# Turned up-products in a routed feed-forward: each tile's expert weights copied by ScalarE into a ring

## The chip, the cores and the metric

The kernel runs on one core of one Trainium2 chip. The metric is the device time of one execution in microseconds (us), as the median of a few runs.

## The reference, cut to what matters

The input is 4 sequences of 1024 tokens of width 128, all in float32. Two blocks follow one another, each with a residual connection.

```
x = x + attention(layernorm(x))      # causal; scores over 1024 features / sqrt(1024)
x = x + experts(layernorm(x))

def experts(x):                                   # E = 8 experts, K = 2, D = 128, H = 256
    scores = softmax(x @ gate_w.T)
    top_scores, sel = top_k(scores, 2)            # two experts for each token
    # tokens sorted by expert, then for the rows of each expert e
    y = (silu(xe @ w1[e]) * (xe @ w3[e])) @ w2[e] # 128 -> 256 (twice) -> 128
    out[token] += y * score                       # two rows come back for each token
```

## The kernel before, in words

A tile is 128 rows. The attention part works through 32 tiles of queries in "slots" (`s` from -3 to 39 in the code), two sequences at a time, so that a tile with many blocks of keys follows one with as many. For each tile TensorE (PE) forms scores, VectorE (DVE) takes the maximum, ScalarE (ACT) the exponential, PE turns the probabilities and multiplies them with the values (`weigh`), and DVE adds the residual and the second layernorm. GpSimd (POOL) works out the power -1/2 for both layernorms (`rstd_1`, `rstd_2`).

Routing follows 4 to 5 slots behind in groups of 4 tiles. Every token's normalised row is scattered twice by POOL, by indirect DMA, into `expert_rows` in HBM, sorted by expert (`scatter`, 64 of them). DVE works out a list of 72 routed tiles: which 128 rows (`row0`) and which expert (`wcol`, a column offset) each has. The list has two parts: the first 32 tiles can run when 5 of the 8 groups are scattered, the rest when all are.

The routed part runs over these 72 tiles in groups of 8 (`LANES`). The first group (`m` = 0) is interleaved with the last slots of routing, the second (`m` = 1) is written out, and the rest run in hardware loops (`Fori`), each engine with its own. For a tile `t`:

- SyncE (SP) loads the 128 rows into `xt` once the rows of tile `t - 8` have been weighted (`load`).
- PE turns `xt` (`turn_x`, two tiles ahead), DVE copies the result out of PSUM in two parts, a rounded one `xTh` and the rest `xTl` (`out_x`, `rest_x`).
- PE forms both up products at once, 512 columns wide, as three matmuls (`up`): the activations stand still and the weights `W13` of the tile's expert move through, at an address that comes from a register. The weights too stand in two parts, rounded and rest.
- ACT takes silu of the first 256 columns, DVE multiplies it with the other 256 (`gated`), PE turns the result (`turn_g`, one tile behind), ACT copies it out (`out_g`, to `gTs`), PE multiplies by `w2` (`down`, two tiles behind; again at an address from a register).
- DVE scales by the router's score (`weighted`, to `ysb`), and POOL stores the 128 rows by indirect DMA into `choice_rows` (`store`, 72 of them). `ysb` has 16 places.

At the start of each group of 8, PE reads 12 column offsets from `wcol` into its registers (`weights_of`). POOL splits the weights in the first 8 slots: for each expert a cast to the rounded type and a subtraction for the rest (`split`), from a raw buffer that SP fills two experts ahead.

From tile 57 on, SP puts the first fetches of the final sum between its loads of `xt` (`after_load`): at tile 57 it waits until the first 48 stores have landed, and issues `fetch(0)` before it goes on to the load of tile 58. DVE adds these rows from tile 55 on (`ADD_AT`). When the last store has landed, SP fetches the other three chunks, DVE adds them and ACT writes the output.

Of the kernel before, what the change touches and what calls it, by code (L numbers as in the profile page):

```python
# [62 lines left out]
PARTS = 2  # L63
WIDE = H // P * D
UP = PARTS * 2 * H // WIDE
LIST0 = 4
# [23 lines left out]
def build(nc, x, w_q, w_k, w_v, w_o, gate_w, w1, w2, w3, out):  # L90
    f32, bf16 = mybir.dt.float32, mybir.dt.bfloat16
    f32r = mybir.dt.float32r
# [8 lines left out]
    with ctx:  # L101
# [11 lines left out]

        W13 = sb("W13", [P, E * PARTS * 2 * H], f32r)
        W13e = W13[:, :].rearrange("p (e s h) -> p e s h", e=E, s=PARTS)
        w2_sb = sb("w2_sb", [P, E * H // P * D])
# [47 lines left out]
        row0, wcol = sb("row0", [1, NT], i32), sb("wcol", [1, LIST0 + NT], i32)  # L164
# [8 lines left out]
        w13_raw = ysb[:, 0:2 * 2 * H // D, :].rearrange("p (z a) d -> p z (a d)", z=2)  # L173
# [10 lines left out]
        raw_in, split_hi, split_lo = [sem("raw_in0"), sem("raw_in1")], sem("split_hi"), sem("split_lo")  # L184
# [18 lines left out]
        xTh_rdy = sem("xTh_rdy")  # L203
        xT_mm, xT_rdy, h_mm, sil_rdy, g_rdy = sem("xT_mm"), sem("xT_rdy"), sem("h_mm"), sem("sil_rdy"), sem("g_rdy")
        gT_mm, gT_rdy, y_mm, y_rdy = sem("gT_mm"), sem("gT_rdy"), sem("y_mm"), sem("y_rdy")
# [3 lines left out]
        N_CONST, N_PADS, M_TILES = 6, 11 + K * N_DESTS, NT // LANES  # L209
# [63 lines left out]
        def _(sp):  # L273
# [99 lines left out]
        def _(pool):  # L373
# [40 lines left out]
            def routing_constants():  # L414
# [10 lines left out]
                nc.gpsimd.memset(wcol[:, 0:LIST0].bitcast(f32), 0.0).then_inc(pads_rdy, 1)  # L425
# [22 lines left out]
            def split(e):  # L448

                pool.wait_ge(raw_in[e % 2], 32 * (e // 2 + 1))  # L450
                nc.gpsimd.tensor_copy(W13e[:, e, 0, :], w13_raw[:, e % 2, :]).then_inc(split_hi, 1)
                pool.wait_ge(split_hi, e + 1)
                nc.gpsimd.tensor_tensor(W13e[:, e, 1, :], w13_raw[:, e % 2, :], W13e[:, e, 0, :].bitcast(f32),
                                        ALU.subtract).then_inc(split_lo, 1)

# [7 lines left out]
            for s in range(LAST_SLOT + 1):  # L463
# [8 lines left out]
                if s < E:  # L472
                    split(s)
# [14 lines left out]
                if s >= FIRST_STORE:  # L488
                    store(0, s - FIRST_STORE)
                elif waiting and s > N_TILES:  # L490
                    pool.wait_ge(gT_rdy, s - N_TILES)
                    scatter(*waiting.pop(0))
# [14 lines left out]
        def _(pe):  # L507
# [123 lines left out]
            def up(m, j, w):  # L631

                t = m * LANES + j
                pe.wait_ge(xT_rdy, t + 1)

                hi, lo = W13[:, ds(w * UP, 2 * H)], W13[:, ds(w * UP + 2 * H, 2 * H)]
# [4 lines left out]
            def turn_g(m, j):  # L641

                t = m * LANES + j
                pe.wait_ge(g_rdy, t + 1)
                for c in range(H // P):
                    i = nc.tensor.transpose(bank[4 + j % 2][:, c * P:(c + 1) * P], g[:, j % 2, c * P:(c + 1) * P],  # L646
                                            identf[:, :])
                i.then_inc(gT_mm, 1)

            def down(m, j, w):  # L650
                t = m * LANES + j
                pe.wait_ge(gT_rdy, t + 1)
                if isinstance(m, int) and m == 0:

                    wait(pe, y_rdy, t)
                    if t == 0:
                        pe.wait_ge(x1_rdy, N_TILES)

                for c in range(H // P):
                    i = mm(product_bank(m, j)[:, 0:D], gTs[:, j % 2, c * P:(c + 1) * P],  # L660
                           w2_sb[:, ds(w + c * D, D)],
# [3 lines left out]
            def weights_of(m):  # L665

                _, w = nc.values_load_multi_w_load_instructions(
                    wcol[0:1, ds(m * LANES, LIST0 + LANES)], engines=[pe.engine], min_val=0,
                    max_val=(E - 1) * WIDE, skip_runtime_bounds_check_because=IN_RANGE)
                return w  # L670

            def step(m, j, w):
# [3 lines left out]
                up(m, j, w[LIST0 + j])  # L676
# [4 lines left out]
                if not static or t >= 1:  # L681
                    turn_g(m + (j - 1) // LANES, (j - 1) % LANES)
                if not static or t >= 2:
                    down(m + (j - 2) // LANES, (j - 2) % LANES, w[LIST0 + j - 2])
# [18 lines left out]
            pe.wait_ge(list_rdy, 1)  # L703
            w = weights_of(0)
# [479 lines left out]
```

## Time and profile before

| what | us |
|---|---|
| median of 3 runs | 277.76 |
| lowest, highest | 276.79, 278.87 |
| the profiled execution: its own time | 277.55 |
| its span, first to last instruction | 275.7 |

| engine | busy us | share of the span |
|---|---|---|
| PE (matmul) | 236.3 | 86% |
| PEld (weight load) | 196.0 | 71% |
| DVE | 212.3 | 77% |
| POOL | 180.4 | 65% |
| ACT | 127.3 | 46% |

The profile records one execution. The attention part lies between about 20 and 138 us of the span, the routed part between 138 and 261 us, the final sum behind that. Records of float32 matmuls come in pairs: one 128x128 product is two weight loads and two matmuls (144 products of `weigh` are 288 records), while a turn is one of each. The times of PE's records overlap, so what a matmul costs in a stream is the distance from one start to the next.

### The profile page before, as it was taken

To read this page: it belongs to the slowest core of one execution; us is meant where nothing else is said; L and a number is where in the kernel's file an instruction comes from. 1 tells how busy PE (TensorE), PEld (TensorE's weight loads), DVE (VectorE), ACT (ScalarE), POOL (GpSimd) and SP (SyncE) were. 2 spreads that over 40 slices of the span, in tenths; PEclk is the share of its full clock that TensorE was granted. 3 is DMA by queue.
4 is the path that set the end of the run, shared out by engine and by line. 5 is a ranking of instruction groups with operands and counts; after the bars stand their busy time and mean duration, and the time that the engine had idled before them with its cause. 6 is when DMAs were issued, how large, how long until landed. Compare 5 with 4: busy or idle time off the path is not lost.

```text
span 275.7 us, 5993 instructions
## 1 busy us (share of the span) xinstructions
PE 236.3 (86%) x1619; PEld 196.0 (71%) x1620; DVE 212.3 (77%) x944; ACT 127.3 (46%) x347; POOL 180.4 (65%) x230
## 2 busy tenths in 40 slices
PE   0879898999999999999878998989999999989700
PEld 0866676887887787878846686878787887878500
DVE  1449999787669989986677899878787878989514
ACT  1126654656536566555537343544444544544300
POOL 2568985776738888838517777777777756565710
PEclk9999999999999999999999999999999999999955
DMA  6992250101101111105002333453332325678256
GB/s 211 329 294 81 78 156 2 50 29 32 49 2 50 39 51 40 51 11 130 31 0 72 97 89 91 106 148 117 92 101 87 101 82 180 208 211 247 87 167 194
DMA packets 31145, 28.94 MB, mean 105 GB/s; under 512 B 4360, under 2 KB 25872, under 8 KB 31120
## 3 DMA queue, kind: packets, MB, share of 16 engines
q1 hardware_dynamic: 25168, 18.81, 24.9%
q0 software_dynamic: 4352, 9.05, 9.1%
q10 hardware_dynamic: 1600, 0.79, 1.0%
q8 instruction: 11, 0.18, 0.3%
q14 instruction: 14, 0.11, 0.1%
HBM read 16.40 MB, written 12.22 MB: 104 GB/s over the span
## 4 chain that ended last, share of the span: by engine, by line
PE 68%; DVE 16%; DMA 4%; issue 4%; ACT 3%; POOL 2%; SPq 1%; POOLq 0%; DVEq 0%
PE weighed L598 10%; PE scores L545 9%; PE scores L637 6%; PE scores L639 5%; PE scores L638 5%; PE weighed L660 5%; PE turned L572 5%; PE turned L646 5%; PE mixed L660 4%; PE mixed L559 2%; PE scores L629 2%; DVE xn L833 2%; DVE X L1140 2%; DMA TL<-L_attn_w_k 2%; PE mixed L560 2%
## 5 line engine op out<-in xcount | busy, mean ns | idle before, releaser
L444 POOL DMA_INDIRECT choice_rows<-ysb,ydest x72 | 69.4, 965 | 29.3 <-issue 20.9
L435 POOL DMA_INDIRECT expert_rows<-rows,slots x64 | 63.3, 989 | 29.3 <-issue 14.8
L769 ACT ACTIVATE sil<-scores 128x256 f32<-128x256 f32 x72 | 27.7, 385 | 64.2 <-PE scores L639 63.4
L637 PE MATMUL scores<-W,xTh 128*128 x72 | 34.6, 480 | 5.3 <-issue 2.9
L598 PE MATMUL weighed<-TL,PT 128*128 128x128 f32 x288 | 37.9, 277 | 0.6 <-DVE X L849 0.6
L545 PE MATMUL scores<-XX,TL 128*128 128x512 f32 (+3 forms) x96 | 36.7, 491 | 0.8 <-ACT TL L749 0.7
L598 PEld LDWEIGHTS weighed<-TL,PT 128*128 128x128 f32 x288 | 34.7, 192 | 0.8 <-issue 0.8
L1019 DVE CAST xTh<-scores 128x128 fp32r<-128x128 f32 x72 | 20.7, 287 | 16.7 <-PE scores L629 16.5
L749 ACT ACTIVATE TL<-mixed 128x264 f32<-128x264 f32 (+2 forms) x38 | 13.6, 357 | 43.0 <-PE mixed L562 37.4
L1029 DVE TENSOR_TENSOR g<-sil,scores 128x256 f32<-128x256 f32 x72 | 30.0, 416 | 3.1 <-ACT sil L769 2.4
L646 PE MATMUL turned<-identf,g 128*128 128x128 f32 x144 | 27.9, 275 | 2.2 <-DVE g L1029 2.2
L838 DVE TENSOR_REDUCE negmax<-scores 128x1 f32<-128x128 f32 (+7 forms) x32 | 23.7, 742 | 7.5 <-PE scores L546 7.2
L774 ACT ACTIVATE gTs<-turned 128x256 f32<-128x256 f32 x72 | 27.7, 385 | 2.9 <-PE turned L646 2.8
L639 PE MATMUL scores<-W,xTl 128*128 x72 | 28.5, 395 | 0.0
L638 PE MATMUL scores<-W,xTh 128*128 x72 | 28.2, 392 | 0.0
L388 POOL TENSOR_TENSOR rstd<-ve,halves 128x1 f32<-128x1 f32 x32 | 18.8, 586 | 10.5 <-DVE ve L862 10.1
L660 PE MATMUL weighed<-w_sb,gTs 128*128 x160 | 24.6, 276 | 0.3 <-ACT gTs L774 0.2
L646 PEld LDWEIGHTS turned<-identf,g 128*128 128x128 f32 x144 | 17.5, 140 | 10.2 <-DVE g L1029 4.4
L763 ACT ACTIVATE Pr<-scores,negmax 128x128 f32<-128x128 f32 (+7 forms) x32 | 23.8, 743 | 1.0 <-DVE negmax L838 0.9
L757 ACT ACTIVATE PT<-turned 128x512 f32<-128x512 f32 (+3 forms) x48 | 21.8, 488 | 2.4 <-PE turned L572 0.6
L545 PEld LDWEIGHTS scores<-XX,TL 128*128 128x128 f32 x96 | 16.1, 194 | 9.1 <-issue 7.6
L572 PE MATMUL turned<-identf,Pr 128*128 128x128 f32 x144 | 21.9, 279 | 0.0
(138 smaller groups left out, 516.5 us busy)
## 6 DMA issues: line engine op xcount, KB each, us to landing
xt<-expert_rows SPq DMA_DIRECT2D x72, 66.0 KB, 1.9
XX<-choice_rows SPq DMA_DIRECT2D x16, 256.0 KB, 3.1
ysb<-L_ffn_w SPq DMA_DIRECT2D x16, 128.0 KB, 2.3
choice_rows<-ysb,ydest POOLq DMA_INDIRECT x72, 2.3
X<-L_attn_in_features SPq DMA_DIRECT2D x2, 512.0 KB, 9.1
expert_rows<-rows,slots POOLq DMA_INDIRECT x64, 2.4
out<-X SPq DMA_DIRECT2D x4, 256.0 KB
expert_rows<-padrows SPq DMA_DIRECT2D x1, 528.0 KB
```

Of the source, the lines that this page charges most:

```text
L435: nc.gpsimd.indirect_dma_start(xs, bass.IndirectOffsetOnAxis(ap=slots[:, u, k:k + 1], axis=0), rows[:, u % ROWS_RING, k, :], None).then_in ...
L444: nc.gpsimd.indirect_dma_start(yb, bass.IndirectOffsetOnAxis(ap=ydest[:, q:q + 1], axis=0), ysb[:, q, :], None).then_inc(y_out[q], 16)
L545: mm(pS[u % 2][:, c:c + n * P], TL[:, u, 0:P], keys, start=True, stop=c + 512 < w)
L572: i = nc.tensor.transpose(pT[n % 2][:, kt % 4 * P:(kt % 4 + 1) * P], Pr[:, u % 2, kt * P:(kt + 1) * P], identf[:, :])
L598: i = mm(pO[:, 0:D], PT[:, u % 2, kt * P:(kt + 1) * P], TL[:, keys_of(u)[0] + PAIR * kt, P:2 * P], start=kt == 0, stop=kt == blocks(u) - 1)
L637: mm(bank[2 + j % 2], xTh[:, j % 2, :], hi, start=True, stop=False)
L638: mm(bank[2 + j % 2], xTh[:, j % 2, :], lo, start=False, stop=False)
L639: mm(bank[2 + j % 2], xTl[:, j % 2, :], hi, start=False, stop=True).then_inc(h_mm, 1)
L646: i = nc.tensor.transpose(bank[4 + j % 2][:, c * P:(c + 1) * P], g[:, j % 2, c * P:(c + 1) * P], identf[:, :])
L660: i = mm(product_bank(m, j)[:, 0:D], gTs[:, j % 2, c * P:(c + 1) * P], w2_sb[:, ds(w + c * D, D)], start=c == 0, stop=c == H // P - 1)
L769: copy(sil[:, j % 2, :], bank[2 + j % 2][:, 0:H], ACT.Silu).then_inc(sil_rdy, 1)
L1029: v.tensor_tensor(g[:, j % 2, :], sil[:, j % 2, :], bank[2 + j % 2][:, H:2 * H], ALU.mult).then_inc(g_rdy, 1)
```

## The change

The up products are turned: the weights stand still, 128 columns at a time, and the turned activations `xT` move through. The result of a tile then lies with the hidden features on the partitions, in four pieces of 128 in one PSUM bank, so that the gated product is already in the layout that `down` needs. `turn_g` and `out_g` go. So do the split into two parts of weights and activations (`split`, `rest_x`), and the third matmul: the up products are plain float32.

A standing operand cannot be chosen from a register here, so ACT copies the tile's three weight matrices (768 columns of `W`) at a register's offset into one of four places of a ring `Wt` (`stage`), two tiles ahead (`SET` is 768, `RING` 4, `AHEAD` 2). ACT reads the offsets from `wcol`, PE none. `sil` and `g` now have four places, and the up products go round four PSUM banks. `Wt`'s place is free when `down` of four tiles before is done (`y_mm`). The weights come in by four large DMAs with no wait between them.

PE in its loop, one step. Before (L629 is `turn_x`, L646 `turn_g`, L660 `down`, L637 to L639 `up`):

```order
L629 MATMUL scores<-identf,xt 128x128 [waits xt_in0]
L646 MATMUL turned<-identf,g 128x128 [waits g_rdy]
L646 MATMUL turned<-identf,g 128x128
L660 REGISTER_ALU [waits gT_rdy]
L660 MATMUL mixed<-w_sb,gTs 128x128
L660 ISA
L660 MATMUL mixed<-w_sb,gTs 128x128
L634 REGISTER_ALU
L637 ISA [waits xT_rdy]
L637 MATMUL scores<-W,xTh 128x512
L638 ISA
L638 MATMUL scores<-W,xTh 128x512
L639 MATMUL scores<-W,xTl 128x512
```

The same step now (L610 is `turn_x`, L634 `down`, L618 `up`):

```order
L610 MATMUL scores<-identf,xt 128x128 [waits xt_in5]
L634 MATMUL weighed<-Wt,g 128x128 [waits y_rdy,g_rdy]
L634 MATMUL weighed<-Wt,g 128x128
L615 REGISTER_ALU
L618 MATMUL scores<-xT,Wt 128x128 [waits Wt_rdy,xT_rdy]
L618 MATMUL scores<-xT,Wt 128x128 x3
```

Two turns and three wide products have become four narrow products, and `up` waits for ACT's copy.

ACT in its loop, two tiles. Before (L769 is `silu`, L774 `out_g`):

```order
L769 ACTIVATE sil<-scores 128x256 [waits h_mm]
L774 ACTIVATE gTs<-turned 128x256 [waits gT_mm]
L768 REGISTER_ALU
L769 ACTIVATE sil<-scores 128x256 [waits h_mm]
L774 ACTIVATE gTs<-turned 128x256 [waits gT_mm]
```

Now (L735 is `silu`, L730 `stage`):

```order
L735 ACTIVATE sil<-turned 128x256 [waits h_mm]
L730 ISA [waits y_mm]
L730 ACTIVATE Wt<-W 128x768
L734 REGISTER_ALU
L735 ACTIVATE sil<-turned 128x256 [waits h_mm]
L730 ISA [waits y_mm]
L730 ACTIVATE Wt<-W 128x768
```

The copy of 256 columns has become one of 768, which waits for a `down` instead of a turn.

POOL at the start of the slots, before (L451 and L453 are `split`, L388 `rstd_2`, L384 `rstd_1`):

```order
L451 CAST W<-ysb 128x512 [waits raw_in0]
L453 TENSOR_TENSOR W<-ysb,W 128x512 [waits split_hi]
L388 TENSOR_TENSOR rstd<-ve,halves 128x1 [waits ve2_rdy]
L451 CAST W<-ysb 128x512 [waits raw_in1]
L453 TENSOR_TENSOR W<-ysb,W 128x512 [waits split_hi]
L388 TENSOR_TENSOR rstd<-ve,halves 128x1 [waits ve2_rdy]
```

Now (L380 is `rstd_2`, L376 `rstd_1`):

```order
L380 TENSOR_TENSOR rstd<-ve,halves 128x1 [waits ve2_rdy]
L376 TENSOR_TENSOR rstd<-ve,halves 128x4 [waits ve1_rdy]
L380 TENSOR_TENSOR rstd<-ve,halves 128x1 [waits ve2_rdy] x4
```

The sixteen operations of `split` are gone from between the powers.

```diff
@@ names and memory
-        W13 = sb("W13", [P, E * PARTS * 2 * H], f32r)
-        w2_sb = sb("w2_sb", [P, E * H // P * D])
+        W = sb("W", [P, E * SET])
+        Wt = sb("Wt", [P, RING, SET])
-        xTh, xTl = sb("xTh", [P, 2, P], f32r), sb("xTl", [P, 2, P], f32r)
-        sil, g = sb("sil", [P, 2, H]), sb("g", [P, 2, H])
-        gTs = sb("gTs", [P, 2, H])
+        xT = sb("xT", [P, 2, P])
+        sil, g = sb("sil", [P, RING, H]), sb("g", [P, RING, H])
@@ SP
-            sp.dma_start(w2_sb[:, :].rearrange("p (e d) -> p e d", d=D),
-                         w2.rearrange("e (t p) d -> p (e t) d", p=P)).then_inc(w_in, 16)
-            for e in range(E):
-                if e >= 2:
-                    sp.wait_ge(split_lo, e - 1)
-                sp.dma_start(w13_raw[:, e % 2, 0:H], w1[e]).then_inc(raw_in[e % 2], 16)
-                sp.dma_start(w13_raw[:, e % 2, H:2 * H], w3[e]).then_inc(raw_in[e % 2], 16)
+            for half, w in enumerate((w1, w3)):
+                sp.dma_start(We[:, :, half * H:(half + 1) * H], w.rearrange("e p h -> p e h")).then_inc(w_in, 16)
+            w2v = w2.rearrange("e (t p) d -> p e t d", p=P)
+            for c in range(H // P):
+                sp.dma_start(We[:, :, 2 * H + c * D:2 * H + (c + 1) * D], w2v[:, :, c, :]).then_inc(w_in, 16)
@@ POOL
-                if s < E:
-                    split(s)
@@ PE
+            def up(m, j):
                 t = m * LANES + j
                 pe.wait_ge(xT_rdy, t + 1)
-                mm(bank[2 + j % 2], xTh[:, j % 2, :], hi, start=True, stop=False)
-                mm(bank[2 + j % 2], xTh[:, j % 2, :], lo, start=False, stop=False)
-                mm(bank[2 + j % 2], xTl[:, j % 2, :], hi, start=False, stop=True).then_inc(h_mm, 1)
+                pe.wait_ge(Wt_rdy, t + 1)
+                for c in range(2 * H // P):
+                    i = mm(bank[2 + j % RING][:, c * P:(c + 1) * P], Wt[:, j % RING, c * P:(c + 1) * P],
+                           xT[:, j % 2, :], start=True, stop=True)
+                i.then_inc(h_mm, 1)
...
+            def down(m, j):
                 t = m * LANES + j
                 pe.wait_ge(g_rdy, t + 1)
+                if not isinstance(m, int) or m > 0:
+                    pe.wait_ge(y_rdy, t - 1)
...
-            with pe.Fori(2, M0) as m:
-                w = weights_of(m)
+            with pe.Fori(2, M_TILES - 1) as m:
                 for j in range(LANES):
-                    step(m, j, w)
+                    step(m, j)
@@ ACT
+            def stage(m, j, w):
+                if not isinstance(m, int) or m >= 1:
+                    act.wait_ge(y_mm, m * LANES + j - RING + 1)
+                elif j >= RING:
+                    act.wait_ge(y_mm, j - RING + 1)
+                copy(Wt[:, j % RING, :], W[:, ds(w * (SET // WIDE), SET)], ACT.Copy).then_inc(Wt_rdy, 1)
...
+            with act.Fori(1, M0 - 1) as m:
+                w = weights_of(m, LANES)
                 for j in range(LANES):
                     silu(m, j)
-                    out_g(m + (j - 1) // LANES, (j - 1) % LANES)
+                    stage(m + (j + AHEAD) // LANES, (j + AHEAD) % LANES, w[j])
@@ DVE
-                v.tensor_copy(xTh[:, j % 2, :], bank[j % 2][:, 0:P]).then_inc(xTh_rdy, 1)
-            def rest_x(m, j):
-                dve.wait_ge(xTh_rdy, m * LANES + j + 1)
-                v.tensor_tensor(xTl[:, j % 2, :], bank[j % 2][:, 0:P], xTh[:, j % 2, :].bitcast(f32),
-                                ALU.subtract).then_inc(xT_rdy, 1)
+                v.tensor_copy(xT[:, j % 2, :], bank[j % 2][:, 0:P]).then_inc(xT_rdy, 1)
```

## Rows read from the trace of the kernel before

**Rows 1.** The page: the TensorE clock granted, in 40 slices of the span.

```profile
PEclk9999999999999999999999999999999999999955
```

**Rows 2.** Chain of waits in order of time: start us, length us, what.

```profile
23.59 1.35 DVE xn L833
...
35.86 1.17 DVE rows L870
38.12 1.29 DVE xn L833
...
138.93 0.49 PE scores L637
...
156.64 0.49 PE scores L637
...
170.14 0.49 PE scores L637
...
195.61 0.50 PE scores L637
...
208.22 0.50 PE scores L637
```

**Rows 3.** Timeline, one step: start us, length us, engine, line, operation, tiles, [idle <-releaser].

```profile
201.03 0.39 ACT L769 ACTIVATE sil<-scores 128x256 f32<-128x256 f32 x1 [0.76 <-PE scores L639]
...
201.16 0.61 PE L660 MATMUL weighed<-w_sb,gTs 128*128 x4
...
201.53 0.48 PE L637 MATMUL scores<-W,xTh 128*128 x1
...
201.84 0.39 PE L638 MATMUL scores<-W,xTh 128*128 x1
...
202.07 0.39 PE L639 MATMUL scores<-W,xTl 128*128 x1
...
202.30 0.27 PE L629 MATMUL scores<-identf,xt 128*128 128x128 f32 x1
...
202.41 0.38 PE L646 MATMUL turned<-identf,g 128*128 128x128 f32 x2
...
202.63 0.61 PE L660 MATMUL mixed<-w_sb,gTs 128*128 x4
```

**Rows 4.** Two groups of tiles: length, busy PE, PEld, DVE, ACT, POOL, clock, DMA.

```profile
156.64:170.14 13.50, 12.26 (x80) 10.39 (x81) 12.24 (x50) 5.76 (x16) 10.45 (x11) 1.00 0.35 98
...
195.61:208.22 12.61, 12.06 (x81) 10.44 (x81) 9.91 (x41) 5.70 (x16) 9.58 (x10) 1.00 0.33 97
```

**Rows 5.** Timeline of POOL in the routed part: a scatter, then stores.

```profile
145.19 1.03 POOL L435 DMA_INDIRECT expert_rows<-rows,slots  x1 [0.20 <-issue]
...
218.56 0.96 POOL L444 DMA_INDIRECT choice_rows<-ysb,ydest  x1 [0.31 <-issue]
...
225.28 0.96 POOL L444 DMA_INDIRECT choice_rows<-ysb,ydest  x1 [0.52 <-issue]
...
261.70 0.96 POOL L444 DMA_INDIRECT choice_rows<-ysb,ydest  x1 [0.30 <-issue]
```

**Rows 6.** Timeline of SP's queue: the first fetch of the final sum.

```profile
228.49 1.02 SPq L341 DMA_DIRECT2D XX<-choice_rows  x2
```

**Rows 7.** Timeline of POOL in the first slots: one `split`.

```profile
23.59 1.26 POOL L453 TENSOR_TENSOR W<-ysb,W 128x512 fp32r<-128x512 f32 x1
```

**Rows 8.** Timeline of DVE in the first slots: `norm1` and `norm2` undisturbed.

```profile
21.46 0.33 DVE L833 TENSOR_SCALAR xn<-X,mv,rstd 128x128 f32<-128x128 f32 x1
...
28.14 0.40 DVE L870 TENSOR_SCALAR rows<-X,mv,rstd 128x256 f32<-128x256 f32 x1
```

**Rows 9.** Groups by line: busy us, mean ns of one | idle before.

```profile
L598 PEld LDWEIGHTS weighed<-TL,PT 128*128 128x128 f32 x288 | 34.7, 192 | 0.8 <-issue 0.8
...
L779 ACT ACTIVATE elog<-dlog 128x32 f32<-128x32 f32 x8 | 1.9, 233 | 0.3 <-DVE dlog L890 0.3
...
L792 ACT ACTIVATE PT<-turned 128x512 f32<-128x512 f32 x1 | 0.6, 598 | 1.2 <-PE turned L611 1.2
```

**Rows 10.** Timeline of PE: a `weigh` of 16 matmuls after a wait.

```profile
136.00 2.02 PE L598 MATMUL weighed<-TL,PT 128*128 128x128 f32 x16 [0.61 <-DVE X L849]
```

More of the change, by code:

```diff
@@ L680, in step @@
                     turn_x(m + (j + 2) // LANES, (j + 2) % LANES)
[L681 to L682 removed]
                 if not static or t >= 2:
[L684 removed]
+                    down(m + (j - 2) // LANES, (j - 2) % LANES)
                 if m_is_0 and has_tl(N_TILES + j):
@@ L710, in _ @@
             for j in range(LANES):
-                step(0, j, w)
+                step(0, j)
             pe.wait_ge(place_rdy, NG)
-            w = weights_of(1)
             for j in range(LANES):
-                step(1, j, w)
-            with pe.Fori(2, M0) as m:
-                w = weights_of(m)
+                step(1, j)
+            with pe.Fori(2, M_TILES - 1) as m:
                 for j in range(LANES):
-                    step(m, j, w)
-            pe.wait_ge(list_rdy, 2)
-            with pe.Fori(M0, M_TILES - 1) as m:
-                w = weights_of(m)
-                for j in range(LANES):
-                    step(m, j, w)
-            w = weights_of(M_TILES - 1)
+                    step(m, j)
             for j in range(LANES):
-                step(M_TILES - 1, j, w)
-            turn_g(M_TILES - 1, LANES - 1)
+                step(M_TILES - 1, j)
             for j in range(LANES - 2, LANES):
-                pe.wait_ge(y_rdy, NT - LANES + j - 1)
-                down(M_TILES - 1, j, w[LIST0 + j])
+                down(M_TILES - 1, j)
         @block.scalar
@@ L764, in exps, with weights_of @@
                      accum_out=rowsum[:, u:u + 1]).then_inc(p_rdy, 1)
+            def weights_of(m, n):
+                _, w = nc.values_load_multi_w_load_instructions(
+                    wcol[0:1, ds(m * LANES + AHEAD, n)], engines=[act.engine], min_val=0,
+                    max_val=(E - 1) * WIDE, skip_runtime_bounds_check_because=IN_RANGE)
+                return w
+            def stage(m, j, w):
[4 more added lines that the diff above has]
+                copy(Wt[:, j % RING, :], W[:, ds(w * (SET // WIDE), SET)], ACT.Copy).then_inc(Wt_rdy, 1)
             def silu(m, j):
                 act.wait_ge(h_mm, m * LANES + j + 1)
-                copy(sil[:, j % 2, :], bank[2 + j % 2][:, 0:H], ACT.Silu).then_inc(sil_rdy, 1)
-            def out_g(m, j):
-                act.wait_ge(gT_mm, m * LANES + j + 1)
-                copy(gTs[:, j % 2, :], bank[4 + j % 2][:, 0:H], ACT.Copy).then_inc(gT_rdy, 1)
+                copy(sil[:, j % RING, :], bank[2 + j % RING][:, 0:H], ACT.Silu).then_inc(sil_rdy, 1)
             def exp_logits(gr):
@@ L781, in _ @@
             for s in range(-XT_LEAD, LAST_SLOT + 1):
+                if s == N_TILES:
+                    act.wait_ge(list_rdy, 1)
+                    act.wait_ge(w_in, 64)
+                    _, w = nc.values_load_multi_w_load_instructions(
+                        wcol[0:1, 0:AHEAD + LANES], engines=[act.engine], min_val=0,
+                        max_val=(E - 1) * WIDE, skip_runtime_bounds_check_because=IN_RANGE)
+                    for j in range(AHEAD):
+                        stage(0, j, w[j])
                 if s >= N_TILES:
@@ L800, in _ @@
                     exp_logits(group_at(s, ROUTE_LAG))
-            with act.Fori(1, M_TILES) as m:
+            with act.Fori(1, M0 - 1) as m:
+                w = weights_of(m, LANES)
                 for j in range(LANES):
                     silu(m, j)
-                    out_g(m + (j - 1) // LANES, (j - 1) % LANES)
-            out_g(M_TILES - 1, LANES - 1)
+                    stage(m + (j + AHEAD) // LANES, (j + AHEAD) % LANES, w[j])
+            act.wait_ge(list_rdy, 2)
+            with act.Fori(M0 - 1, M_TILES - 1) as m:
+                w = weights_of(m, LANES)
+                for j in range(LANES):
+                    silu(m, j)
+                    stage(m + (j + AHEAD) // LANES, (j + AHEAD) % LANES, w[j])
+            w = weights_of(M_TILES - 1, LANES - AHEAD)
+            for j in range(LANES):
+                silu(M_TILES - 1, j)
+                if j + AHEAD < LANES:
+                    stage(M_TILES - 1, j + AHEAD, w[j])
             for c in range(N_EARLY, NF):
@@ L1053, in tile_step @@
                     weighted(r - 1, q + OUT_LANES - 2)
-                if more:
-                    rest_x(*of(q + 2))
             def statistics(u0):
@@ L1111, in _ @@
                         out_x(0, j)
-                        rest_x(0, j)
                 if s >= N_TILES:
```

63 lines of the change are left out of this document (16 added, 47 removed).

## The prediction

> **What bounds the kernel now.** I read the clock first. It stands at full speed, the upper of its two levels (2.4 GHz), from the first slice to the one in which PE's work ends [rows 1]; so durations from different stages can be compared, and I add nothing for the clock.
>
> The chain of waits comes next [rows 2]. From tile 0 of the routed part (138.93) to the end it goes mostly through PE: the `up` products that open tiles 8, 16, 32 and 40 stand on it. The same pieces give the pace: 17.7 us for the first eight tiles, 13.5 for the second, 12.61 from tile 32 to 40. In the first slots, though, the chain's longest steps are DVE's: a normalisation of 1.35 us, others of 1.17 and 1.29.
>
> The timeline of one step shows why PE sets the pace [rows 3]. From one `down` to the next it is 1.47 us, and every start follows the one before at a streaming distance: four records of `down` in 0.45 us, three wide products about 0.23 us apart, a turn of 0.11, two more to 0.22. That adds up to 1.47: there is no idle time inside a step. Eight steps would be 11.8 us; the group took 12.61, so 0.85 us goes at each group's start, where PE loads registers and branches.
>
> The busy times of two groups show what stands behind PE [rows 4]: DVE with 9.9 of 12.6 us (12.2 of 13.5 in the second group, where it also works out the list), then POOL with 9.6, ACT with 5.7. POOL's figure misleads, and its timeline says how [rows 5]: from the scatter at 145.19 to the store at 218.56 it starts 58 operations one after the other, 73.37 us, 1.265 us each, without a pause. It works off a backlog, since for 16 stores a scatter stands between. Behind 218.56 there are 28 starts to the last store at 261.70; at 1.265 us they would take 35.4 us and took 43.1. **POOL therefore has only 7.7 us of slack to the end.** And SP's queue issues the first fetch of the final sum at 228.49 [rows 6], 3.2 us behind the start of store 47 (225.28), for which it waits.
>
> **The change part by part.**
>
> *Split gone.* POOL's subtraction at 23.59 runs exactly beside DVE's normalisation of 1.35 us [rows 2, 7]; undisturbed, that takes 0.33 us and the one of two rows 0.40 [rows 8]. The three on the chain are longer by 1.02, 0.77 and 0.96, together 2.75 us. What is late next there is PE with its own chain through the slots, so I take 2.0 us. Bounds: 0 if PE takes it all, 3.5 if powers that wait behind `split` on POOL come earlier too. The weights' four DMAs stand in SP's queue where the old ones stood, behind all loads of `x`, and are wanted 100 us later: nothing.
>
> *First eight tiles.* `up` of tile 0 no longer waits for the rest part (about -0.4 us). ACT's two first copies come after its last exponential, some 4 us before tile 0 starts. In the slots shared with routing ACT's order is silu, turned rows, copy, logits; the copy makes the logits about 0.4 us later, which eats the gain. I take -1, between -2 and +1.
>
> *PE's step.* The three wide products (0.70 us) and two turns (0.22) go; four products of 128x128 come, eight records. Records of that form stream at 0.11 us in `down` [rows 3]: 0.89 us. The step becomes 0.89 + 0.11 + 0.45 = 1.44 us: the new products cost nearly what they replace, **a gain of only 0.03 us a tile**, 2 us in all.
>
> *PE's registers.* The load goes, the branch stays. PE can queue work beyond a branch only as far as ACT's copy is ahead, by the sum below some 0.35 us. I take 0.2 us for a group's start in place of 0.85; bounds 0 and 0.85. A group becomes 8 x 1.44 + 0.2 = 11.75 us, 0.86 less.
>
> *ACT's step.* Silu stays at 0.39 us [rows 3]. The copy of 768 columns has no row. A copy of 512 out of PSUM took 598 ns, one of 32 out of SBUF 233 ns [rows 9]; their slope, 0.76 to 0.83 ns a column, gives 0.79 to 0.85 us. I take 0.83; bounds 0.79 and 1.2 (twice the 512). ACT's step is then 1.22 us of 1.44. In the chain: the copy waits for `down` of two tiles before, whose result lands about 0.2 us into the next step; it ends 1.05 us into it, and PE wants it at 1.44. Slack 0.35 us. Behind the copy ACT has the next silu (wanted at 1.1 us), so it loses nothing; its register load can run beside the copy. Cost nothing, if the cover holds; a register load left bare (0.85 us, as on PE) would cost PE some 0.2 us a group.
>
> *Weight loads.* A step has 13 instead of 10. In the rows each takes 192 ns [rows 9], yet sixteen matmuls of `weigh`, each with its load, take 2.02 us even after a wait [rows 10], 0.12 us apart: the loads are covered, and I charge nothing. The Trainium skill, "TensorE: Matmul & The Clock Gate", Part 3 ("What overlaps and what doesn't"), says the opposite: a weight load overlaps a matmul in flight only where it uses other rows of the array, and these use all. By it three more loads of 192 ns in each of 72 tiles would add 41 us; the rows speak against it.
>
> *DVE.* It loses `rest_x`, 72 operations, and is left with about 0.9 us a tile. That matters in the second group, where it stands at 12.2 of 13.5 us [rows 4]: I let that group take 11.75 too, -1.75.
>
> **The sum.** PE comes to tile 56 earlier by 2.0 (slots), 1.0 and 1.75 (first two groups) and 5 x 0.86: 9 us. POOL does not follow. Its stream starts 2 us earlier (it hangs on the slots), then keeps 1.265 us: store 47, now at 225.28, could start at 218.56 + 4 x 1.265 = 223.6, less 2 = 221.6. SP waits for it before it loads tile 58, so its fetch comes at 221.6 + 3.2 = 224.8, 3.7 us earlier than now, not 9. There PE stands still for about 3 us and DVE, whose addition at tile 55 wants the fetched rows, for 4: **the new wait**. PE goes on with tile 57 at about 228.3 (fetch 1, load 1 and landing, 1.5). Fifteen steps of 1.44, one group's start, and 1.9 us for the last silu, gating, `down` and weighting bring the last row to about 252. POOL's own floor is 218.56 + 28 x 1.265 - 2 = 252.0. Both meet: the last store starts at 252.5 instead of 261.70, **9.2 us earlier**; behind it nothing changes. The profiled execution took 277.55 us, 0.2 below the median, which I neglect: 277.55 - 9.2 = **268.3 us**.
>
> **The rivals.** A measurement of this kernel tells about 1% from no change, that is 275.0 to 280.5.
>
> 1. *As summed, with the unknown costs at their bounds*: slots 0 to 3.5, the wait at tile 57 a little longer or shorter: 265.5 to 271.5. Chance 0.57.
> 2. *The wait at tile 57 hits harder.* DVE stops with rows 54 onward not weighted, POOL runs dry, and everything behind is delayed by up to 3 us; or the slots give nothing as well: 271.5 to 275. For it: SP's fetch is only 3.2 us behind its store already [rows 5, 6]. Chance 0.20.
> 3. *PE's queue limits.* After a wait 30 records of `weigh` came in 1.74 us, 58 ns each [rows 10]; if that is what PE can be fed at, 26 records are 1.51 us, and with the register arithmetic of the loop 1.58, today's mean (12.61 / 8). Then only the slots gain: 275.5, within 1%. Against: a full queue streams at 0.11 a pair, and the step now has fewer register instructions. Chance 0.12.
> 4. *ACT becomes the bound, and the kernel slower.* Copy, silu and two handovers of 0.1 us follow one another in a ring, since the copy waits for `down`. Above a copy of 1.0 us ACT's step passes today's mean of 1.58. At the upper bound of 1.2 it is 1.79: 72 x 0.21 - 2 gives +13, about 291 us. Against: both rows of copies put it at 0.85. Chance 0.06.
> 5. *Weight loads that are not covered*, by the 0.11 us at which they follow one another: 3 x 0.11 x 72 - 2 = +22, 299 us. The steps of today have no room for bare loads. Chance 0.01. The skill's rule above is this rival.
> 6. *The slots gain more* and POOL starts earlier still: below 265.5. Chance 0.04.
>
> The range from 265 to 275 holds rivals 1 and 2 and part of 6, near 0.8. Faster by over 1%: 0.81; within: 0.12; slower: 0.07.
>
> **What would show it.** In the profile after: no normalisation over 0.6 us in the first slots; eight tiles in 11.6 to 12.0 us between tiles 16 and 56; copies of 0.8 us on ACT, and PE waiting for none of them; POOL's stores 1.265 us apart without a pause from the scatters to beyond store 47; SP waiting for a store some microseconds at tile 57, and DVE's first addition waiting for its rows. Copies above 1.0 us, PE idle before `up` on ACT, or pairs of records more than 0.12 us apart would prove me wrong; so would a POOL that falls idle before store 47.

## The result, and the profile after

| kernel | median us | lowest, highest | ratio to before, 95% interval |
|---|---|---|---|
| before (10 runs beside it) | 277.32 | | |
| after (10 runs) | 273.29 | 272.4, 277.06 | 0.9857 [0.9822, 0.9893] |

The change makes the kernel 1.4% faster: 4 us, where 9 were forecast. Two of the ten executions of after, 276.56 and 277.06 us, were slower at a lower mean clock (0.955, the others 0.974 to 0.979) and are left out of the ratio. The profiled execution took 273.07 us, its span is 271.3 us, and the last store starts at 257.50 instead of 261.70. The clock is full as far as PE works, as in [rows 1]. The page of after, the engines' busy time and the clock:

```profile
PE 232.5 (86%) x1835; PEld 207.0 (76%) x1835; DVE 193.5 (71%) x872; ACT 158.6 (58%) x348; POOL 165.5 (61%) x213
...
PEclk9999999999999999999999999999999999999965
```

Next the stretches that answer to [rows 4], cut at the silu of tiles 0, 8, 16, 32, 40, 56 and 64 (length, then busy time of PE, PEld, DVE, ACT, POOL, clock, DMA share, GB/s):

```profile
135.88:154.90 19.02, 15.52 (x133) 14.09 (x131) 13.21 (x70) 13.02 (x27) 12.17 (x13) 1.00 0.21 58
154.90:168.33 13.43, 12.22 (x105) 11.70 (x104) 11.72 (x45) 9.39 (x17) 10.08 (x12) 1.00 0.34 96
193.96:206.62 12.66, 11.82 (x106) 11.66 (x106) 8.18 (x32) 9.29 (x17) 9.61 (x11) 1.00 0.35 95
232.00:243.96 11.96, 11.05 (x100) 10.89 (x99) 10.28 (x37) 9.29 (x16) 7.04 (x8) 1.00 0.70 210
```

The group from 193.96 takes 12.66 us; before it took 12.61. The forecast was 11.75. Laid side by side, silu of tile 0 starts at 135.88 (before 139.93), of tile 8 at 154.90 (157.63), of tile 16 at 168.33 (171.13), of tile 56 at 232.00 (234.49). The kernel is 4.05 us ahead when the routed part opens, loses 1.31 in the first eight tiles, and holds 2.5 to 2.8 from there to tile 56. Behind it 1.7 come back: the last load reads only six registers, and the stretch from tile 56 to 64 takes 11.96 us where it took 13.01. So nearly nothing of the gain is from the products that were changed.

One step looks as forecast, though. The timeline of after, one step (start, length, engine, line, operation, tiles, form, [idle <-releaser]):

```profile
200.64 0.61 PE L634 MATMUL weighed<-Wt,g 128*128 128x128 f32 x4
...
201.09 1.06 PE L618 MATMUL turned<-xT,Wt 128*128 128x128 f32 x8
...
201.38 0.84 ACT L730 ACTIVATE Wt<-W 128x768 f32 x1 [0.26 <-PE weighed L634]
...
201.98 0.27 PE L610 MATMUL scores<-identf,xt 128*128 128x128 f32 x1
...
202.09 0.61 PE L634 MATMUL mixed<-Wt,g 128*128 128x128 f32 x4
```

From `down` to `down` it is 1.45 us, without a gap in PE, and the copy takes 0.84 us. What makes 12.66 of eight such steps stands at a group's start. The timeline there:

```profile
191.61 0.84 ACT L730 ACTIVATE Wt<-W 128x768 f32 x1 [0.26 <-PE weighed L634]
...
192.76 1.06 PE L618 MATMUL scores<-xT,Wt 128*128 128x128 f32 x8
...
193.96 0.39 ACT L735 ACTIVATE sil<-scores 128x256 f32<-128x256 f32 x1 [1.51 <-PE scores L618]
...
194.24 0.83 ACT L730 ACTIVATE Wt<-W 128x768 f32 x1
...
195.22 0.35 PE L618 MATMUL turned<-xT,Wt 128*128 128x128 f32 x1 [0.84 <-ACT Wt L730]
```

and the two `down` around it:

```profile
193.77 0.61 PE L634 MATMUL weighed<-Wt,g 128*128 128x128 f32 x4
...
196.29 0.61 PE L634 MATMUL mixed<-Wt,g 128*128 128x128 f32 x4
```

The chain of waits names what the timeline leaves out (start, length, what):

```profile
191.95 1.90 ACTq L719
...
194.24 0.84 ACT Wt L730
...
195.22 0.35 PE turned L618
```

`ACTq` is ACT's sequencer, and L719 is `weights_of`, the load of eight offsets into registers. It starts at 191.95, beside the copy, but takes 1.90 us; the copy ends at 192.45, so **1.40 us of the load are bare**. ACT's next silu, whose input has long been there, starts 1.51 us after ACT fell idle, the copy behind it comes late, and PE stands still before `up`. PE's own waits (us in total, times, longest) show it:

```profile
PE turned L618 <- ACT Wt L730: 4.8, 6, 0.9
```

Six waits, 4.8 us, 0.8 each. That is only the gap between records which overlap. From `down` to `down` it is 2.52 us there instead of 1.45: **the load costs PE 1.07 us a group**, which is what 12.66 has over eight steps of 1.45. So 0.33 of the 1.40 us are covered. Before, PE lost 0.85 us at the same place to its own load [rows 3, 4]. The change has not taken the register load off the path; it has moved it to ACT, where in this kernel it takes twice as long: 1.90 us for eight registers, 0.90 for PE's twelve.

In the first slots the change works. DVE's normalisations beside the former `split` [rows 2, 7] are short, as in [rows 8]; the timeline of after:

```profile
22.68 0.34 DVE L813 TENSOR_SCALAR xn<-X,mv,rstd 128x128 f32<-128x128 f32 x1
...
24.75 0.33 DVE L813 TENSOR_SCALAR xn<-X,mv,rstd 128x128 f32<-128x128 f32 x1
...
39.41 0.33 DVE L813 TENSOR_SCALAR xn<-X,mv,rstd 128x128 f32<-128x128 f32 x1
```

POOL, which was to store without a pause, waits for rows. Its timeline, answering to [rows 5], and SP's first fetch, answering to [rows 6]:

```profile
218.24 0.96 POOL L435 DMA_INDIRECT choice_rows<-ysb,ydest  x1 [0.49 <-issue]
221.21 0.96 POOL L435 DMA_INDIRECT choice_rows<-ysb,ydest  x1 [2.01 <-DVE ysb L1014]
222.47 0.96 POOL L435 DMA_INDIRECT choice_rows<-ysb,ydest  x1 [0.30 <-issue]
...
225.33 0.81 SPq L333 DMA_DIRECT2D XX<-choice_rows  x2
...
257.50 0.96 POOL L435 DMA_INDIRECT choice_rows<-ysb,ydest  x1 [0.30 <-issue]
```

### The profile page after: what moved, and what is told of

Read it like the earlier page. It is cut to its first block, busy times and chain, and to the rows that moved or that the text cites. A ratio compares the mean times of both kernels' runs of the same rounds, so it can differ in the third digit from the quotient of the medians.

```text
span 271.3 us, 6237 instructions
## 1 busy us (share of the span) xinstructions
PE 232.5 (86%) x1835; PEld 207.0 (76%) x1835; DVE 193.5 (71%) x872; ACT 158.6 (58%) x348; POOL 165.5 (61%) x213
## 4 chain that ended last, share of the span: by engine, by line
PE 69%; DVE 9%; ACTq 6%; ACT 5%; DMA 4%; issue 3%; POOL 2%; SPq 1%; POOLq 0%; DVEq 0%
PE turned L618 12%; PE weighed L579 11%; PE scores L526 10%; PE scores L618 7%; PE turned L553 6%; ACTq L719 5%; PE weighed L634 5%; PE mixed L634 4%; PE mixed L540 3%; ACT Wt L730 3%; PE scores L610 2%; PE mixed L541 2%; DMA TL<-L_attn_w_k 2%; DMA XX<-choice_rows 2%; PE mixed L543 1%
## 5 line engine op out<-in xcount | busy, mean ns | idle before, releaser
L730 ACT ACTIVATE Wt<-W 128x768 f32 x72 | 60.6, 843 | 16.2 <-PE weighed L634 9.0
L618 PE MATMUL turned<-xT,Wt 128*128 128x128 f32 x288 | 38.8, 278 | 4.9 <-ACT Wt L730 4.8
L618 PEld LDWEIGHTS turned<-xT,Wt 128*128 128x128 f32 x288 | 35.0, 192 | 6.2 <-issue 6.0
L618 PE MATMUL scores<-xT,Wt 128*128 128x128 f32 x288 | 38.6, 277 | 0.4 <-DVE xT L999 0.3
L618 PEld LDWEIGHTS scores<-xT,Wt 128*128 128x128 f32 x288 | 35.0, 192 | 0.9 <-DVE xT L999 0.8
L999 DVE COPY xT<-scores 128x128 f32<-128x128 f32 x72 | 20.6, 288 | 18.6 <-PE scores L610 18.4
L380 POOL TENSOR_TENSOR rstd<-ve,halves 128x1 f32<-128x1 f32 x32 | 19.0, 593 | 20.3 <-DVE ve L842 19.9
L634 PE MATMUL weighed<-Wt,g 128*128 128x128 f32 x160 | 24.7, 277 | 3.0 <-DVE ysb L1014 3.0
L1004 DVE TENSOR_TENSOR g<-sil,scores 128x256 f32<-128x256 f32 x36 | 15.0, 417 | 12.7 <-ACT sil L735 12.2
L634 PEld LDWEIGHTS weighed<-Wt,g 128*128 128x128 f32 x160 | 21.0, 191 | 3.8 <-DVE g L1004 3.8
L735 ACT ACTIVATE sil<-scores 128x256 f32<-128x256 f32 x36 | 13.8, 382 | 14.1 <-PE scores L618 10.5
```

The source lines that it names most:

```text
L618: i = mm(bank[2 + j % RING][:, c * P:(c + 1) * P], Wt[:, j % RING, c * P:(c + 1) * P], xT[:, j % 2, :], start=True, stop=True)
L634: i = mm(product_bank(m, j)[:, 0:D], g[:, j % RING, c * P:(c + 1) * P], Wt[:, j % RING, 2 * H + c * D:2 * H + (c + 1) * D], start=c == 0, ...
L730: copy(Wt[:, j % RING, :], W[:, ds(w * (SET // WIDE), SET)], ACT.Copy).then_inc(Wt_rdy, 1)
L999: v.tensor_copy(xT[:, j % 2, :], bank[j % 2][:, 0:P]).then_inc(xT_rdy, 1)
```

## The experiments

The theory after this first look: ACT's load costs each group what PE's load cost before, and the forecast's other terms stand behind it. The rivals: the copy itself, or the weight loads, hold PE back; or the wait at tile 57 does. (That the copy is needed, because a standing operand can't be chosen from a register, no run here tests.)

**The load taken out.** From tile 10 on ACT copies expert 0 from a fixed place and reads no offset; the choice of the expert is left out there.

```diff
-                w = weights_of(m, LANES)
-                    stage(m + (j + AHEAD) // LANES, (j + AHEAD) % LANES, w[j])
+                    stage(m + (j + AHEAD) // LANES, (j + AHEAD) % LANES, 0)
```

> The changed kernel, but from tile 10 on ScalarE copies the weights of expert 0 at a fixed address and loads no registers (the choice of the expert is left out). Theory A (ScalarE's register load, 1.9 us in its queue at each group's start, starves TensorE by 0.85 us): a group of eight tiles falls from 12.65 to 11.6-11.9 us, no wait of TensorE for a copy of over 0.1 us is left, and the routed part ends earlier until the stores set the end: 4 to 6 us faster than the changed kernel, 267 to 269.5 us, with the wait of SyncE and TensorE at tiles 55 to 58 that the prediction named. Rival B (the loop's branch, or the copies themselves, make the 0.85 us): groups stay above 12.4 us and the time at 272 to 274 us.

Measured: 269.8 us, ratio 0.9726 [0.9676, 0.9775]. Its profile is of its longest execution (274.6 us, the others 268.8 to 270.58). A group in it, at full clock:

```profile
203.38:214.97 11.59, 11.59 (x106) 11.59 (x105) 8.28 (x32) 9.83 (x16) 8.85 (x10) 1.00 0.37 98
```

PE has no idle time left in it: eight steps of 1.45 and nothing at the group's start. Copies and weight loads are all there, so neither holds PE back. From tile 56 to 64, however, it takes 18.3 us: PE stands still for 3.75 us before the turn of tile 58, and the granted clock is at its lower level (1.2 GHz) from 229.2 to 236.0.

**A deeper ring.** The loads stay; `Wt` gets eight places, and ACT copies four tiles ahead.

```diff
-RING, AHEAD = 4, 2
+RING, WRING, AHEAD = 4, 8, 4
-        Wt = sb("Wt", [P, RING, SET])
+        Wt = sb("Wt", [P, WRING, SET])
-                    act.wait_ge(y_mm, m * LANES + j - RING + 1)
+                    act.wait_ge(y_mm, m * LANES + j - WRING + 1)
```

> The changed kernel with eight places in the ring of weights and ScalarE four tiles ahead in place of two; the register loads stay. Theory A: ScalarE has 1.84 us of free time in a group (8 x 1.45 less 8 x 1.22) against a load that costs it 1.5 us, so a deeper ring hides nearly all of the load: groups of 11.6 to 12.0 us, 267 to 270 us. Rival B (the load or ScalarE's total work, not the depth, sets the pace): groups of 12.2 us or more, 271 to 274 us.

Measured: 270.92 us, ratio 0.9742 [0.9687, 0.9797]. Its profile is of its longest execution (272.42 us). Two stretches of it, tiles 40 to 48 and 56 to 64:

```profile
203.03:214.62 11.59, 11.59 (x106) 11.59 (x105) 8.27 (x32) 8.93 (x16) 8.85 (x10) 1.00 0.36 98
226.22:242.69 16.47, 13.47 (x106) 13.41 (x107) 11.14 (x38) 8.93 (x17) 10.97 (x11) 0.90 0.76 218
```

The groups are as short as without a load. But that the depth hides the load isn't shown, for the load itself is short here (ns, shortest, median, longest):

```profile
L719 ACTq TENSOR_LOAD <-wcol x8: 551/608/759, 154.4 to 241.6; - x8
```

Eight registers, as in after, where they took 1.90 us. Two things changed at once: ACT is further ahead, and since `AHEAD` is 4, its load begins at place 8m + 4 of `wcol` and not at 8m + 2. In the group shown the load starts at 202.2, takes 0.67 us and so ends some 0.2 us behind the copy (202.69), less than the 0.33 us that were covered in after. By that estimate a load of this length would have cost nothing with four places either.

And 4.9 us of what is gained are lost again from tile 56 on. The timeline there, SP, DVE and PE:

```profile
225.04 0.81 SPq L333 DMA_DIRECT2D XX<-choice_rows  x2
...
228.77 0.69 DVE L1112 TENSOR_TENSOR X<-X,XX 128x512 f32<-128x512 f32 x1 [2.85 <-DMA XX<-choice_rows]
...
229.22 0.47 PE L610 MATMUL scores<-identf,xt 128*128 128x128 f32 x1 [3.04 <-DMA xt<-expert_rows]
...
229.49 1.19 PE L634 MATMUL mixed<-Wt,g 128*128 128x128 f32 x4
...
230.47 1.92 PE L618 MATMUL scores<-xT,Wt 128*128 128x128 f32 x8
```

This is the wait that the prediction described: SP holds the load of tile 58 until store 47 has landed, PE stands still for 3.04 us, DVE waits 2.85 us for the fetched rows. One thing was not in it: behind the standstill the records are twice as long (`down` 1.19 instead of 0.61), and the granted clock stands at the lower level, 1.2 GHz, until 232.5.

**Is the load's cost one of the load or of its registers?** Two loads of four registers in a group instead of one of eight:

```diff
-                w = weights_of(m, LANES)
                 for j in range(LANES):
+                    if j % 4 == 0:
+                        w = weights_of(m, 4, j)
                     silu(m, j)
```

> The changed kernel, but ACT reads its eight column offsets in two loads of four, one before tile 0 and one before tile 4 of each group. What is in dispute is what the load of 1.9 us is made of. In the changed kernel it ends 1.40 us behind the copy before it and costs PE 0.85 us, so the cover is 0.55 us. If the cost is fixed for a load (it waits for the copy and then takes 1.4 us whatever it reads): PE loses 0.85 us twice in a group, groups of 13.5 us instead of 12.65, and 279 to 280 us. If it goes by the register: each load ends about 0.70 us behind its copy, PE loses 0.15 us twice, groups of about 11.95 us, and 270 to 271 us (there the wait at tile 57 takes some of the gain, as in the kernels with hidden loads).

And one load of twelve, four of them not used:

```diff
-                w = weights_of(m, LANES)
+                w = weights_of(m, LANES + 4)
```

> The changed kernel, but each load reads twelve offsets (as PE's did in the kernel before), of which four are not used. Fixed cost of a load: nothing changes, groups of 12.65 us, 273 us. Cost by the register (1.40 us for eight, 0.175 each): the load ends 2.1 us behind the copy, groups of 13.35 us, 278 us.

Measured: halves 269.81 us, ratio 0.9732 [0.9683, 0.9781]; twelve 282.27 us, ratio 1.0163 [1.0101, 1.0224], slower than the kernel before. The loads (ns, shortest, median, longest), in after:

```profile
L719 ACTq TENSOR_LOAD <-wcol x8: 1447/1900/2112, 152.9 to 242.5; - x8
```

with two loads of four (the longest is the last one, of six):

```profile
L719 ACTq TENSOR_LOAD <-wcol x15: 902/950/1809, 152.7 to 237.6; - x15
```

and with twelve:

```profile
L719 ACTq TENSOR_LOAD <-wcol x8: 1457/2738/2992, 154.3 to 252.0; - x8
```

In the kernel before, PE's load of twelve:

```profile
L667 PEldq TENSOR_LOAD <-wcol x9: 865/901/1454, 133.2 to 244.9; - x9
```

0.95, 1.90 and 2.74 us for 4, 8 and 12 registers: **in these three kernels 0.23 us a register, and no fixed part**; PE read twelve in 0.90, 0.075 each. So the load doesn't wait for the copy; it is long. The Trainium skill, "Runtime: NRT & Kernel Launch", "Instruction fetch mechanics", gives about 200 ns a register for such a load out of HBM. Here the offsets lie in SBUF; the rows of these three kernels come near that figure, PE's do not.

**Nor do all of ACT's, so the engine alone doesn't make the price.** In the ring of eight ACT read eight in 0.61 us, and with the late fetches, further down, in 0.56:

```profile
L719 ACTq TENSOR_LOAD <-wcol x8: 378/556/812, 152.0 to 233.8; - x8
```

That is 0.07 to 0.08 a register, PE's price. And ahead of the loops ACT reads ten in 1.25 us in after, but twelve in 1.10 and 1.09 in the two kernels with the ring of eight. The cheap loads, on PE, SP (eight in 0.53) and ACT alike, begin at a multiple of four in their list and read a multiple of four; the dear ones begin two places further (8m + 2, 8m + 6). But no run moves only the place: whether that, or how far ACT is ahead, makes the load long stays open.

With halves, a load ends 0.2 to 0.4 us behind its copy, and a group takes 11.67 us, 0.08 more than without a load; I had expected 11.95. The expectation's cover of 0.55 us (1.40 - 0.85) took PE's gap for the price; by the length of the groups it is 0.33 (1.40 - 1.07). With twelve the group is 13.51 us (13.35 expected). That its time is 4 us above the expected 278 comes from the first two groups (21.3 and 15.8 us, against 19.0 and 13.4 in after); in them its profile shows 6.8 us at the lower clock.

The kernel with halves is also the nearest to what the prediction summed: the load nearly free, the fetch still at tile 57. Its store 47 starts at 219.78 and SP's fetch at 222.12; PE stands still for 1.10 us, and the clock stays full:

```profile
226.27 0.33 PE L610 MATMUL scores<-identf,xt 128*128 128x128 f32 x1 [1.10 <-DMA xt<-expert_rows]
```

Its last store starts at 253.11.

**The wait at tile 57 removed.** With the ring of eight, fetches and additions are put later, so that SP finds store 47 landed:

```diff
-FETCH_AT = [57, 60, 63, 66, 69]
-ADD_AT = [55, 58, 61, 64, 67]
+FETCH_AT = [60, 63, 65, 67, 69]
+ADD_AT = [58, 61, 63, 65, 67]
```

> The ring of eight weight places with ACT four tiles ahead, and the fetches and additions of the final sum at the later tiles. Theory: with the load hidden, the wait of SP for store 47 at tile 57 costs 4.9 us from tile 56 to 64 (16.47 us instead of 11.59) and, in its profile, 3.4 us of half clock. Put later, SP finds store 47 landed: tiles 56 to 64 in 11.6 to 12 us, no fall of the clock there, and POOL's stores 1.265 us apart set the end: store 71 at 222.6 + 24 x 1.265 = 253.0 instead of 256.7, so about 267 us. Rival, that the additions and fetches then crowd the end and the last store comes no earlier: 270 to 271 us.

Measured: **268.14 us, ratio 0.9668 [0.9602, 0.9734]**, the lowest of all, though its interval overlaps with those of the ring of eight alone and of the halves. Tiles 40 to 48 and 56 to 64 in its profile:

```profile
200.11:211.71 11.60, 11.60 (x106) 11.60 (x105) 8.29 (x32) 8.93 (x17) 8.86 (x10) 1.00 0.37 101
223.30:234.89 11.59, 11.59 (x106) 11.59 (x105) 10.23 (x37) 8.93 (x16) 8.84 (x10) 1.00 0.86 250
```

and POOL's stores 47 and 71:

```profile
220.01 0.96 POOL L435 DMA_INDIRECT choice_rows<-ysb,ydest  x1 [0.31 <-issue]
...
252.43 0.95 POOL L435 DMA_INDIRECT choice_rows<-ysb,ydest  x1 [0.30 <-issue]
```

No standstill, no fall of the clock; DVE has the rows of tile 71 ready at 247.4, some 5 us before POOL stores them. POOL sets the end now: 24 stores in 32.4 us, 1.35 each, somewhat over the 1.265 that I had expected, since some take 1.15 us while the fetches run.

**The same shift alone**, in the changed kernel with its bare load:

> The changed kernel with the first fetches of the final sum put later: between the loads at tiles 60, 63, 65, 67, 69 instead of 57, 60, 63, 66, 69, and DVE's additions at 58, 61, 63, 65, 67 instead of 55, 58, 61, 64, 67. Theory: with ACT's load bare, PE comes to tile 57 so late that SP hardly waits there (eight tiles from 56 take 12.74 us against 12.64); so moving the fetch gains little, 272 to 273.5 us. Rival, that the wait at tile 57 already costs the changed kernel its gain: eight tiles fewer than 12.2 us from 56 to 64 and 270 us or less.

Measured: 275.13 us, ratio 0.9917 [0.9885, 0.9948]. It gains nothing, so the wait at tile 57 was not what held the changed kernel back. But it also comes out above the 272 to 273.5 that I expected. (The 12.74 us that the expectation gives for the tiles from 56 belong to those from 48; after's stretch from 56 to 64 is 11.96 us.) Its profile loses time in two places. The first eight tiles, where nothing was edited, run at a mean clock of 0.84, and the tiles from 56 take 12.94 us:

```profile
136.49:158.17 21.68, 18.45 (x133) 17.24 (x131) 13.34 (x70) 13.06 (x27) 13.88 (x15) 0.84 0.20 58
235.13:248.07 12.94, 12.14 (x109) 11.93 (x107) 10.35 (x37) 9.29 (x16) 7.65 (x8) 1.00 0.82 239
```

In the second place it is again a load on ACT. Its loads read:

```profile
L719 ACTq TENSOR_LOAD <-wcol x8: 1812/1919/2421, 156.0 to 245.6; - x8
```

The longest, 2.42 us, is the last one, of six registers, which now runs beside the fetches; in after the load of six is the shortest, 1.45. The lower clock comes and goes: five of its ten executions had a mean clock of 0.975 to 0.979 and took 273.95 to 274.51 us, the other five 0.958 to 0.973 and 275.74 to 278.86. At the clock that after's executions had it is thus some 1 us above after, as much as its last load is longer.

**The slots.** To see what `split` cost, sixteen operations of its shape and place go back to POOL; they read `padrows` and write to memory that nobody reads:

```diff
+                nc.gpsimd.tensor_copy(parts[:, e % 2, 0, :], idle_in[:, 0:2 * H]).then_inc(split_hi, 1)
+                nc.gpsimd.tensor_tensor(parts[:, e % 2, 1, :], idle_in[:, 0:2 * H], parts[:, e % 2, 0, :].bitcast(f32),
+                                        ALU.subtract).then_inc(split_lo, 1)
```

> The changed kernel with the 16 operations of the old split back in the first eight slots on GpSimd, on other data of the same size and into memory that nobody reads. Theory C (the gain that is left comes from the slots: VectorE's normalisations no longer stand beside split): normalisations of 1.2 to 1.4 us come back, tile 0 of the routed part starts 2.5 to 3.5 us later, 275.5 to 277 us, the gain over the kernel before all but gone. Rival D (the gain comes from another place, as the start or the routed part): no change, 272.5 to 274 us.

and in another kernel fills of the same length, which read nothing:

```diff
+                nc.gpsimd.memset(parts[:, 0:640], 0.0).then_inc(split_hi, 1)
+                nc.gpsimd.memset(parts[:, 640:2048], 0.0).then_inc(split_hi, 1)
```

> As the run with the old split, but with two fills of memory (640 and 1408 columns) for each expert, which keep GpSimd busy about as long and read nothing. Theory C1 (VectorE is held up by GpSimd's reads and writes of on-chip memory of any kind): normalisations of over 1 us as with the split, 275.5 to 277 us. C2 (only operations that read do it): normalisations of 0.33 us, and only powers that wait behind the fills are late: 272.5 to 274.5 us.

Measured: 276.2 us, ratio 0.9952 [0.9922, 0.9982], and 276.21 us, ratio 0.9944 [0.9909, 0.9979]. Either takes back more than half of the change's 4 us: 2.6 and 2.4 by the ratios, 2.9 by the medians. With `split` back, POOL and DVE:

```profile
37.01 1.27 POOL L449 TENSOR_TENSOR parts<-padrows,parts 128x512 fp32r<-128x512 f32 x1
...
37.06 1.29 DVE L828 TENSOR_SCALAR xn<-X,mv,rstd 128x128 f32<-128x128 f32 x1
```

With the fills:

```profile
31.28 1.27 POOL L445 MEMSET parts<- 128x1408 f32 x1
...
31.33 1.29 DVE L823 TENSOR_SCALAR xn<-X,mv,rstd 128x128 f32<-128x128 f32 x1
```

The normalisation that starts just behind POOL's operation ends 0.07 us behind it, after 1.29 us instead of 0.33, whether POOL reads or only writes. The Trainium skill, "SBUF — State Buffer", "Who interferes with whom", says that the two engines share a pair of ports, and that a GpSimd instruction and a VectorE instruction in a mode that uses two ports (`tensor_scalar` can enter one) block each other for the whole instruction; both rows agree.

## Why the prediction was wrong

The forecast was 268.3 us, 9.2 less; it came to 273.3, 4 less. That this lies in the stated range of 265 to 275, and in that of rival 2, is luck: it came there for neither of rival 2's reasons. The sum by its own steps, in silu starts of the two profiles:

| step | forecast | measured in after | with the ring of eight and the fetch late |
|---|---|---|---|
| tile 0 begins | -2.4 | -4.05 | -4.14 |
| first eight tiles, beside that | -0.6 | +1.31 | -0.38 |
| second eight | -1.75 | -0.07 | -1.64 |
| tiles 16 to 56 | -4.3 | +0.31 | -5.03 |
| last store | -9.2 | -4.20 | -9.27 |

**The step that failed is "ACT's step", in its sentence on the register load: that it "can run beside the copy", and that left bare it would cost PE "some 0.2 us a group".** It runs beside the copy for 0.5 of its 1.90 us, 1.40 are bare, and PE loses 1.07 a group: PE idle before `up` on ACT, which the prediction had named as a sign against it. I had no row of such a load on ACT and took PE's 0.85 us for its price. The cover that I had worked out, 0.35 us, was right (0.33); a load of eight at PE's price, 0.60 us by my estimate (8 x 0.075), would have been covered. The length of a group follows that of the load: 11.59 us without one, 11.59 and 11.60 with loads of 0.61 and 0.56 in the two rings of eight, 11.67 with two of 0.95, 12.66 with 1.90, 13.51 with 2.74. Why the load is that long in the changed kernel, and short with `AHEAD` at 4, stays open.

*PE's step* was right: 1.45 us for 1.44 (the three terms add up to 1.45), `up` at 0.11 a record. *PE's registers*: PE loses nothing at a branch where it needn't wait (11.59 is eight steps); I had left 0.2. *The copy*: 0.84 for 0.83. *Weight loads*: free, as the rows before said; the thirteen loads of a step, up to 192 ns each and some 2.4 us in sum, fit in its 1.45 us, against the Trainium skill's rule ("TensorE: Matmul & The Clock Gate", Part 3, "What overlaps and what doesn't") that they would be bare. *DVE in the second group*: right, but only where the load is short (-1.64).

*Split gone*: I took 2.0 us of bounds 0 to 3.5. Putting it back costs 2.4 to 2.9 us by the times. In the profile with `split` back tile 0 begins 2.80 later than in after, but the first normalisation of the slots, which nothing of `split` delays, already comes 0.84 later there (20.52 for 19.68), so that 2.0 arise in the slots. The kernel before has it at 20.59: of the 4.05 us by which tile 0 comes early in after, 0.91 are there before any `split` could act. Another 0.41 is `up` of tile 0, which follows the last `weigh` after 2.52 us instead of 2.93, as forecast. Part of the 0.91 lies in the turns of `w_o`, in before and in after:

```profile
11.12 1.82 PE L611 MATMUL turned<-identf,TL 128*128 128x128 f32 x8
...
11.02 1.04 PE L592 MATMUL turned<-identf,TL 128*128 128x128 f32 x8
```

The granted clock stands at 1.00 in both there, so the prediction's first step, that durations from different stages can be compared by it [rows 1], doesn't hold for these records. Why they differ the rows don't show. In the kernel with twelve registers the turns take 1.79 us too, though it has the change, and the last `weigh` starts only 0.28 us later than in after.

*The wait at tile 57* was right in its place: it came in the kernels whose load costs PE little and whose fetch is at tile 57. In the ring of eight it was right in its length too, fetch at 225.04 for 224.8, PE still for 3.04 us for "about 3", but with luck: tile 0 began late in that profile (138.24), the clock having been low from 17.5 to 24.3. With halves, where tile 0 began at 135.63, PE stood still for 1.10 us. What I hadn't priced is the lower clock behind the longer standstill. Rival 2's picture, POOL without rows to store, shows in the ring of eight (1.55 us idle at 232.8, last store at 256.68), though its 270.9 us lie in the range of rival 1; in the changed kernel itself that wait was not the cause. *POOL's floor* came out in its number, last store at 252.43 for 252.5 with the late fetches, but by two errors that cancel: store 47 started 1.6 us earlier than forecast (220.01 for 221.6), and from there the stores were 1.35 apart and not 1.265. With halves, the fetch where the prediction had it, the last store came at 253.11 and the time to 269.8 us: with the load nearly free, the rest of the sum is 1.5 us off.

Rival 3, PE's queue, had the right look (groups of today's length, only the slots gain) for a wrong reason: records stream at 0.11 us in `up` wherever PE isn't kept waiting. Rivals 4 and 5 are refuted by the copy's 0.84 us and by the groups of 11.59.

## What to carry to other kernels

A small instruction that moves to another engine and another address needs a row of its own: without one, keep its whole range in the forecast. A load of twelve registers took 0.9 us on PE, one of eight 1.9 on ACT, and one of eight 0.6 on ACT again, where it began two places further and ACT was further ahead. An engine that feeds another through a ring is priced by its longest pause, not by its mean step: ACT had 1.22 us of work in a step of 1.45, and one load in eight steps still cost 1.07. When an experiment gives the expected number, check that it worked in the expected way: the deeper ring was built to hide a load of 1.9 us and ran with one of 0.6. And a gain on one engine is worth only as much as the next floor lets through; with the late fetch, POOL's stores set the end.

## What was not expected of the hardware

- A load of registers on ACT took 0.95, 1.90 and 2.74 us for 4, 8 and 12 registers where it began at place 8m + 2 or 8m + 6 of its list, and 0.56 to 0.61 for eight where it began at 8m + 4, with ACT further ahead; PE read twelve in 0.90. The last load, of six, took about 1.45 us in four profiles, 1.81 and 2.42 in others. Which of the two, place or lead, makes the difference stays open.
- Fills on POOL, which read nothing, stretched DVE's normalisation from 0.33 to 1.29 us.
- After PE stood still for 3.04 us at tile 57, the granted clock was at its lower level (1.2 GHz) from 229.1 to 232.5; after 3.75 us, in the kernel without the load, from 229.2 to 236.0; after 1.10 us, with halves, it stayed full. In other places it fell where nothing was edited: from 17.5 to 24.3 in the kernel without the load and in the ring of eight alone, and in the first sixteen tiles for 3.4 us once with the fills, twice with only the fetch put later and twice with twelve registers. What decides it there I didn't find.
